# Attention as one pipeline of 16 units inside a macaron block: single-bank maxima, stacks stored ready-made, preparation spread over the units

## The diff under test

The attention's engine programs are rewritten around one loop over U = -1 ... 15.

- A maximum tile fills one bank and is reduced alone (128x512). The tiles run 40 steps ahead of the scores (one unit and `LEAD` = 8 steps), in a ring of three banks (0 to 2), which the transposed maxima join as a 33rd item of every unit. `mx` is double.
- The columns of a unit's queries and keys are sorted by the parity of the head. The parts are stored into DRAM row by row in the layout of the stacks (12 stores of 64 partitions for a unit, each high part twice), and a stack is loaded by four DMAs instead of fourteen; the zero row for the maxima lies in DRAM from the start.
- Batches 0 and 1 are prepared in front of the loop. Later preparations and all projections but the last stand at given steps of the units: batch b's query and key parts in unit 2b - 3, its values in unit 2b - 2; the projection of batch b and its norm and logits in unit 2b + 2, its ranks and slots in unit 2b + 3. They share banks 3 and 7; scores keep banks 4 and 5, the values bank 6.
- The normalised rows of batches 2 to 7 before the attention and of batches 0 to 6 after it are made by ACT instead of DVE, and both transposed copies (`xT`) and both `osb` copies of those batches too. They have buffers of their own in the second weights of the last three experts, which are loaded again before the second expert stage.

```diff
-    qk_dram = nc.dram_tensor("qk_parts", [2, 4, P, S], F32, kind="Internal").ap()
+    qk_dram = nc.dram_tensor("qk_stacks", [2, 2, 2, 2, 3 * DH + 1, PAIRS, S], F32, kind="Internal").ap()
...
-        mx = sb("mx", [P, 32])
+        mx = sb("mx", [P, 2, 32])
...
+        scratch = w2s[:, E - 3:E].rearrange("p e c d -> p (e c d)")
+        xn_n = scratch[:, 0:TPB * D].rearrange("p (i d) -> p i d", d=D)
+        xn_r = scratch[:, TPB * D:TPB * (D + DX)].rearrange("p (i d) -> p i d", d=DX)
...
+        NU = 2 * B
+        LEAD = 8
+        STORES = 16 * 12
+        LOADS = 16 * 4
...
         def sp_parts(eng, b, c):
...
+            from_ = parts_of(b, c)
+            for n, (hi_rows, lo_rows) in enumerate((((0, 1), (2,)), ((0, 2), (1,)))):
+                for lo, rows in enumerate((hi_rows, lo_rows)):
+                    eng.wait_ge((s_hi, s_lo)[lo], 4 * b + 2 * c + n + 1)
+                    for row in rows:
+                        for par in range(2):
+                            eng.dma_start(stack_rows(b, c, n, row, par), from_[64 * par:64 * par + 64, 2 * n + lo, :].bitcast(F32)
+                                          ).then_inc(s_part, 16)
+            eng.wait_ge(s_part, STORES * (2 * b + c + 1))
...
+        def sp_stack(eng, b, c):
...
+            for par in range(2):
+                p0 = 64 * par
+                eng.dma_start(qst[p0:p0 + 3 * DH + 1, ubuf(U)].bitcast(F32), qk_dram[b % 2, c, 0, par]
+                              ).then_inc(s_ld[ubuf(U)], 16)
+                eng.dma_start(k_by_parity[p0:p0 + 3 * DH, ubuf(U), par].bitcast(F32),
+                              qk_dram[b % 2, c, 1, par, 0:3 * DH]).then_inc(s_ld[ubuf(U)], 16)
...
+        def ring_free(eng, h):
+            U, r = divmod(h - 3, 33)
+            if h < 3:
+                return
+            if r == 2:
+                if U >= 1:
+                    eng.wait_ge(s_mev, U)
+            else:
+                eng.wait_ge(s_red, 32 * U + (r if r < 2 else r - 1) + 1)
...
+        def pe_max(eng, U, s):
...
+            ring_free(eng, 33 * U + (s if s < 2 else s + 1))
+            pair, par, qt = s // 8, s % 2, (s % 8) // 2
+            nc.tensor.matmul(ps[:, max_bank(U, s), :], qst[:, ubuf(U), pair, qt * P:(qt + 1) * P],
+                             kst[:, ubuf(U), 2 * pair + par, :], start=True, stop=True).then_inc(s_mm, 1)
...
+        def dve_max(eng, U, s):
...
+            col = 16 * (s % 2) + s // 2
+            nc.vector.tensor_reduce(mx[:, U % 2, col:col + 1], ps[:, max_bank(U, s), :], AXX, ALU.max
+                                    ).then_inc(s_red, 1)
...
+        def pe_unit(eng, U):
+            scored = 0 <= U
+            pr, vv, pj, rt = prepared(U), valued(U), projected(U), routed(U)
+            for s in range(32):
+                V, t = divmod(32 * (U + 1) + s + LEAD, 32)
+                if V < NU:
+                    pe_max(eng, V, t)
+                if s == 25 and U + 1 < NU:
+                    pe_max_row(eng, U + 1)
+                if scored:
+                    pe_score(eng, U, s)
+                    if s in (10, 18, 26):
+                        for m in (0, 1):
+                            pe_pv(eng, U, (s - 10) // 4 + m)
...
+                if vv is not None:
+                    if s == 0:
+                        eng.wait_ge(s_at, 2 * U - 1)
+                        pe_v(eng, 0, A_BANK)
...
+                if pj is not None:
+                    if s == 8:
...
+                        pe_attnT(eng, pj, 0, T_BANK)
+                    if s == 9:
+                        pe_attnT(eng, pj, 1, A_BANK)
+                    if s in (11, 12):
+                        pe_project(eng, pj, s - 11, T_BANK)
+                    if s in (14, 15):
+                        pe_project(eng, pj, s - 12, A_BANK)
...
+                if pr is not None:
+                    if s == 11:
+                        eng.wait_ge(s_at, 2 * U)
+                        pe_norm(eng, npr, pr, xn_n, chunks=(0,), banks=(A_BANK, T_BANK))
...
+                    if s in (14, 15):
...
+                        pe_qk(eng, 0, 0, s - 14, A_BANK)
+                    if s in (16, 17):
+                        pe_qk(eng, 0, 1, s - 16, T_BANK)
+                    if s in (19, 20):
+                        eng.wait_ge(s_lo, 4 * pr + 1)
+                        pe_qk(eng, 1, 0, s - 19, A_BANK)
+                    if s in (22, 23):
+                        eng.wait_ge(s_lo, 4 * pr + 2)
+                        pe_qk(eng, 1, 1, s - 22, T_BANK)
...
+        def act_unit(eng, U):
...
+            for s in range(32):
+                if scored:
+                    act_exp(eng, U, s)
...
+                if U + 1 < NU and s == 26:
+                    act_max_row(eng, U + 1)
...
-            attention(eng, prep, unit, project)
+            sp_first(eng)
+            for U in UNITS:
+                sp_unit(eng, U)
+            all_sent(eng, r1, B - 2)
+            for e in range(E - 3, E):
+                eng.dma_start(w2s[:, e:e + 1], w2_rows[:, e:e + 1]).then_inc(s_w, 16)
+            sp_result(eng, B - 1)
```

More of the change, by code:

```diff
@@ L105, in macaron_kernel @@
         probs_flat = probs[:].rearrange("p r s -> p (r s)")
+        part_first = [probs_flat[:, n * 4 * S:(n + 1) * 4 * S].rearrange("p (n s) -> p n s", n=4).bitcast(F32R)
+                      for n in range(3)]
         xn0 = [probs_flat[:, n * TPB * DX:(n + 1) * TPB * DX].rearrange("p (i d) -> p i d", d=DX) for n in range(4)]
@@ L245, in macaron_kernel @@
         s_spare = sem("spare_tile_written")
-        s_x1 = sem("x1_loaded")
+        s_x1 = [sem(f"x1_loaded{n}") for n in range(3)]
+        s_zrow = sem("zero_rows_stored")
         s_res = sem("residual_placed")
@@ L253, in macaron_kernel @@
         s_part = sem("parts_stored")
-        s_ld = [sem(f"stack_loaded{c}") for c in range(2)]
+        s_ld = [sem(f"stack_loaded{n}") for n in range(3)]
         s_bias = sem("out_bias_added")
@@ L678, in macaron_kernel, with xbuf, vbuf, ubuf @@
         e0, e1 = expert_engines(x0, r0), expert_engines(x1, r1)
-        def pool_early(eng, b):
-            pool_norm(eng, npr, b)
+        NU = 2 * B
+        LEAD = 8
+        STORES = 16 * 12
+        LOADS = 16 * 4
+        def xbuf(b):
+            return b % 3
+        def vbuf(b):
+            return b % 2
+        def ubuf(U):
+            return U % 3
+        def parts_of(b, c):
+            return part if b >= 2 or 2 * b + c == 0 else part_first[2 * b + c - 1]
+        def prepared(U):
+            b = (U + 3) // 2
+            return b if U % 2 and 2 <= b < B else None
+        def valued(U):
+            b = (U + 2) // 2
+            return b if U % 2 == 0 and 2 <= b < B else None
+        def projected(U):
+            return (U - 2) // 2 if U % 2 == 0 and U >= 2 else None
+        def routed(U):
+            return (U - 3) // 2 if U % 2 and U >= 3 else None
+        def dve_nmr(eng, n, b):
+            eng.wait_ge(n.rstd, b + 1)
+            nc.vector.scalar_tensor_tensor(nmr[:], mv[:, :, 0], -1.0, rstd[:], ALU.mult, ALU.mult
+                                           ).then_inc(n.nmr, 1)
+        def act_rows(eng, n, b, xn, tiles):
+            eng.wait_ge(n.nmr, b + 1)
+            for i in tiles:
+                nc.scalar.activation(xn[:, i, 0:D], x[:, xbuf(b) * TPB + i, :], ACT.Identity,
+                                     bias=nmr[:, i:i + 1], scale=rstd[:, i:i + 1]).then_inc(n.xn, 1)
+        def act_norm_chunk(eng, n, b, c, bank):
+            eng.wait_ge(n.tp, 2 * b + c + 1)
+            nc.scalar.copy(xT[:, c, :], ps[:, bank, :]).then_inc((n.ev0, n.ev1)[c], 1)
+        def pool_bias(eng, b):
             eng.wait_ge(npr.xn, TPB * b + TPB)
@@ L686, in pool_early @@
                                     ).then_inc(s_bias, 1)
[L688 to L758, removed]
-                mm.then_inc(s_v, 1)
@@ L775, in sp_stack, with pe_qk @@
-        def sp_stack(eng, b, c, u3):
-            if not isinstance(b, int) or 2 * b + c >= 3:
-                eng.wait_ge(s_sc, 32 * (2 * b + c - 2))
-            k_by_parity = kst[:].rearrange("p u (g r) s -> p u r g s", r=2)
[L779 to L786, removed]
+        def pe_qk(eng, c, n, k, bank):
+            mm = nc.tensor.matmul(ps[:, bank, :], wqkv[:, k, n, P * c:P * c + P], xT[:, k, :],
+                                  start=(k == 0), stop=(k == DC - 1))
+            if k == DC - 1:
+                mm.then_inc(s_qk, 1)
@@ new lines, in pe_v, with act_hi @@
+        def pe_v(eng, i, bank):
+            for k in range(DC):
+                mm = nc.tensor.matmul(ps[:, bank, (i % 2) * D:(i % 2) * D + D], xT[:, k, i * P:(i + 1) * P],
+                                      wqkv[:, k, 2, :], start=(k == 0), stop=(k == DC - 1))
+            if i % 2:
+                mm.then_inc(s_v, 1)
+        def act_hi(eng, b, c, n, bank):
+            eng.wait_ge(s_qk, 4 * b + 2 * c + n + 1)
+            if n == 0 and b >= 2:
+                eng.wait_ge(s_part, STORES * (2 * b + c))
```

(281 more changed lines are left out.)

470 lines of the change are left out of this document (192 added, 278 removed).

## What the kernel has to compute

```python
def attn(X, W_qkv, b_qkv, W_out, b_out):          # 16 heads of width 16
    qkv = (einsum('bse,ef->bsf', X, W_qkv) + b_qkv).reshape(B, S, 16, 48)
    q, k, v = split(qkv, 3, axis=-1)
    a = softmax(einsum('bqhd,bkhd->bhqk', q, k) / sqrt(16), axis=-1)
    out = einsum('bhqk,bkhd->bqhd', a, v).reshape(B, S, 256)
    return einsum('bse,ef->bsf', out, W_out) + b_out

def ffn(x, Wg, W1, W2):                           # 8 experts, 2 of them per token
    probs = softmax(xt @ Wg); topw, topi = top_k(probs, 2); topw /= sum(topw)
    y = relu(xt @ W1[e]) @ W2[e]                  # for each expert e
    return sum over the two experts of topw * y

x = x + 0.5 * ffn(layernorm(x))
x = x + attn(layernorm(x))
x = x + 0.5 * ffn(layernorm(x))
```

## The kernel as it stood

| | before |
|---|---|
| median of 3 runs | 1499.18 us |
| the profiled execution's own time | 1500.72 us |
| its span | 1498.7 us |
| busy PE / PEld | 1276.3 / 801.0 us |
| busy DVE / ACT / POOL | 783.0 / 495.3 / 410.3 us |
| maxima, DVE (128x1024, 256 of them) | 307.9 us, 1220 ns each |
| exponentials, ACT (128x512, 512 of them) | 283.9 us, 597 ns each |
| DMA | 127.68 MB in 102884 packets |

### Its profile

How to read it: one execution, slowest core, us unless ns; L and a number is a source line. 1 busy time by engine, 2 the same in 40 slices (tenths; PEclk the granted TensorE clock), 3 DMA queues, 4 the chain that set the end, 5 groups by cost and what they waited for, 6 DMA issues and landing times.

```text
span 1498.7 us, 22578 instructions
## 1 busy us (share of the span) xinstructions
PE 1276.3 (85%) x5748; PEld 801.0 (53%) x5749; DVE 783.0 (52%) x2038; ACT 495.3 (33%) x931; POOL 410.3 (27%) x328
## 2 busy tenths in 40 slices
PE   4452999999975789999899989898887499999997
PEld 4341666666652344545454555454443266666665
DVE  6553333333333566767767676767572333333333
ACT  3000222222210055554545454545554022222221
POOL 3666333433330000020202120201020333333333
PEclk9999999999996599999999999999999599999999
DMA  9724343434435352434343444333210334434343
GB/s 317 249 82 125 61 64 63 66 65 63 66 48 115 76 99 59 73 97 100 100 100 100 100 100 83 77 90 75 63 36 22 86 58 66 65 64 63 64 65 44
DMA packets 102884, 127.68 MB, mean 85 GB/s; under 512 B 16288, under 2 KB 75680, under 8 KB 102560
## 3 DMA queue, kind: packets, MB, share of 16 engines
q1 hardware_dynamic: 73808, 89.08, 24.3%
q0 software_dynamic: 27456, 36.46, 15.0%
q10 hardware_dynamic: 1552, 1.34, 0.4%
HBM read 64.83 MB, written 63.87 MB: 86 GB/s over the span
## 4 chain that ended last, share of the span: by engine, by line
PE 70%; DVE 11%; POOL 6%; issue 5%; DMA 4%; SPq 1%; ACT 1%; ACTq 0%; DVEq 0%; POOLq 0%
PE ps L584 17%; PE ps L602 16%; PE ps L861 7%; PE ps L798 7%; PE ps L809 5%; POOL xs_lists L454 5%; PE ps L593 4%; DVE mx L959 4%; PE ps L749 4%; DMA qst<-mT 2%; PE ps L575 2%; PE ps L1022 2%; PE ps L757 2%; PE ps L328 2%; DVE parts L312 1%
## 5 line engine op out<-in xcount | busy, mean ns | idle before, releaser
L959 DVE TENSOR_REDUCE mx<-ps 128x2 f32<-128x1024 f32 x256 | 307.9, 1220 | 99.8 <-PE ps L798 99.6
L909 ACT ACTIVATE probs<-ps 128x512 f32<-128x512 f32 x512 | 283.9, 597 | 220.1 <-PE ps L861 210.4
L584 PE MATMUL ps<-w1s,xT 128*128 x576 | 275.8, 602 | 0.6 <-ACT xT L615 0.4
L798 PE MATMUL ps<-kst,qst 128*128 128x512 f32 x512 | 228.9, 465 | 54.5 <-DMA qst<-mT 20.8
L602 PE MATMUL ps<-w2s,osb 128*128 x1152 | 272.2, 379 | 0.0
L861 PE MATMUL ps<-qst,kst 128*128 128x512 f32 x512 | 224.7, 443 | 9.0 <-ACT probs L909 7.2
L602 PEld LDWEIGHTS ps<-w2s,osb 128*128 128x128 f32 x1152 | 207.8, 190 | 22.4
L629 DVE COPY osb<-ps 128x512 f32<-128x512 f32 x144 | 99.6, 692 | 212.3 <-PE ps L593 212.3
L798 PEld LDWEIGHTS ps<-kst,qst 128*128 128x128 f32 x512 | 101.5, 203 | 153.8 <-DVE mx L959 83.4
L670 POOL DMA_INDIRECT out<-attn,tidx x72 | 112.0, 1556 | 192.0 <-DMA out<-attn,tidx 174.4
L670 POOL DMA_INDIRECT x_after_ffn<-attn,tidx x72 | 111.5, 1549 | 190.1 <-DMA x_after_ffn<-attn,tidx 174.6
(11 more groups left out here) (133 smaller groups left out, 1046.3 us busy)
## 6 DMA issues: line engine op xcount, KB each, us to landing
parts<-xs_lists SPq DMA_DIRECT2D x144, 130.0 KB, 2.1
qk_parts<-parts SPq DMA_DIRECT2D x64, 256.0 KB, 4.2
qst<-qk_parts SPq DMA_DIRECT2D x96, 128.0 KB, 4.3
kst<-qk_parts SPq DMA_DIRECT2D x96, 128.0 KB, 6.7
x<-in_L_attn_X SPq DMA_DIRECT2D x8, 512.0 KB, 4.1
w1s<-in_L_ffn_W SPq DMA_DIRECT2D x8, 512.0 KB, 6.6
w2s<-in_L_ffn_W SPq DMA_DIRECT2D x8, 512.0 KB, 7.8
x_after_ffn<-x SPq DMA_DIRECT2D x8, 512.0 KB, 6.6
```

Source lines behind the costliest of these rows:

```text
L584: mm = nc.tensor.matmul(ps[:, 2 + w, :], xsT[:, w, c * P:(c + 1) * P], w1s[:, ds(e, 1), c:c + 1, :].rearrange("p a b f -> p (a b f)"), sta ...
L798: return nc.tensor.matmul(ps[:, s % 4, :], qst[:, u3, pair, qt * P:(qt + 1) * P], kst[:, u3, 2 * pair + par, :], start=True, stop=True)
L909: nc.scalar.activation(probs[:, (32 * ubuf(b, c) + s) % PSLOTS, :], ps[:, 4 + s % 2, :], ACT.Exp, scale=LOGIT_SCALE).then_inc(s_exp, 1)
L959: nc.vector.tensor_reduce(dst, ps[:, bk:bk + 2, :].unsqueeze(2), AXX, ALU.max).then_inc(s_red, 1)
```

## Measured

The edit cost 7.3% of the run time.

The kernel after takes 1608.28 us in the median of 4 runs (1607.58 to 1611.9), before 1499.26 us in the same comparison: a ratio of 1.0733, interval 1.0709 to 1.0757. It is 109 us slower.

What follows compares the result with a forecast made beforehand. The prediction took the attention to be bound by sequential work, not one engine's rate. Six full batches saving 7 us each give 42; the ends save more, the front returns some: net 47 us, hence 1,452 us, range 1,400 to 1,492.

Steps and rivals of the forecast that it cites:

- the front gives some of that back: Before the attention loop: two preparations and twelve stores per unit return part of a few microseconds saved at the ends; unpriced separately.
- The strongest way to be wrong that the prediction named: Attention: single-bank maxima and inserted work break PE-DVE-ACT steps; batch 84 us, front 8 us longer, about 1,519 us; slower 0.11.
- the exponentials would go on through the preparation: Middle of the attention: exponentials continue during preparation, where 22.2 us of preparation and projection had none under way.
- The full batch of 75 us: Middle of the attention: a full batch falls from 82.0 to 75 us; six full batches save 42 us.
- the term for stalls: Full attention batch: stalls add up because queues are two and three banks deep; 67 us floor, 75 us expected.
- PE's work at 67 us: Full attention batch: value, query, key and projection products, maxima, scores, transposes, logits and ranks together set a 67 us floor.
- That wait: Attention batch: PE's wait for the negated maxima's DMA, put at 4.8 us on the chain, should go.
- The prediction's opening: Middle of the attention: the 82.0 us batch is bound by what stands one after another, not one engine's rate.
- the 22.2 us: Attention batch before the change: preparation and projection with no exponential under way, 22.2 of 82.0 us.
- the expert stages did not move: Expert stages: the prediction claimed they do not change.
- a single-bank maximum: DVE in the attention: 670 ns each, 64 per batch instead of 32 double ones of 1,220 ns.
- the terms for the engines' work: Full attention batch: PE needs 67 us, DVE 57 and ACT 48.

## Afterwards

### Why the prediction was wrong

I had forecast 1,452 us (1,400 to 1,492); the kernel after took 1,608 us.

**The main cause: stores whose form kept the DMA engines at a quarter of their time.** The change lays the stacks out in DRAM with stores whose source is 64 partitions but whose destination is described as four pairs times sixteen rows. While only they run, the DMA share (the mean over the sixteen engines) is 0.22 to 0.24 and the rate 66 to 94 GB/s. The same twelve stores of 128 KB, described on both sides as 64 pieces, ran at a share of 0.81 and 178 GB/s, and with nothing but that order of the columns changed the kernel took 1495.2 us instead of 1608.3. That the pieces were also contiguous there is not what did it: with the pieces again 8 KB apart, but still in one loop of 64, the kernel took 1494.9 us at a share of 0.80. The Trainium skill, DMA: Bandwidth & Descriptors, section "Why a DMA increments its semaphore by 16 and not by 1", has the rule: the number of engines is the largest one up to 16 that divides the slowest dimension of both access patterns. For 64 and 4 that gives 4 of 16, and the trace agrees with a share of 0.24 in the 10.5 us in which only these stores ran. The profile does not tell the engines apart, and no run tried another number than four.

**The step that failed: "the front gives some of that back", and no price at all for the stores in the batches.** The prediction counted the stores (twelve for a unit, which is half a batch), set only a few microseconds against them in the front, where the first two batches are prepared, and nothing in the six later preparations. In the trace each set took some 19 us: in the first preparing unit from the first issue at 610.1 to the release at 629.3 us. Six times ACT stood 12 us before the parts of a batch's second half (71.7 us), with the exponentials behind it in its program, and the first exponential came 36.7 us later than before. These two make up 108 us of the 111.5 between the spans. The strongest way to be wrong that the prediction named (84 us for a batch and 8 us in the front) had the engines' steps and the front in it, not the stores, and priced the front at less than a quarter of what it cost. Against the forecast, a batch took 95.1 us on average instead of 75; six times 20 us and the 37 us of the front account for the 156 us by which it missed.

**That the exponentials would go on through the preparation** held for the products and not for the parts: one buffer serves both halves of a batch, so the preparation is only as asynchronous as its stores are fast. A second buffer alone is no cure. With the slow stores kept and buffers of their own for the parts, the kernel took 1543.8 us; ACT's waits and the loss in the front were gone, but PE waited 68.9 us for the key stacks, which those stores feed. Fast stores and own buffers together gave 1469.3 us, 26 us less than fast stores alone.

**The full batch of 75 us was too low as well: the term for stalls was mis-sized.** The sum had PE's work at 67 us and allowed 8 us for stalls. With stores and buffers both mended, a full batch took 81.7 us, against 82.0 before. The 67 holds: by the chain of that batch a maximum or a score takes 0.23 us, a value group 1.84, each of 16 groups of products 0.86 and each of ten groups of transposes 0.44, and with the rest of PE's work I estimate 66 us from these. So the stalls were 15 us and not 8, and they were hardly fewer than before. PE was idle for 7.7 us of the batch, before for 7.5. Of those 7.5 us, 3.4 were the DMA of the negated maxima:

```profile
PE ps L798 <- DMA qst<-mT: 3.4, 1, 3.4
```

That wait did go, as forecast; in its place PE waits for DVE and ACT before inserted pieces (1.8 us before the projection's transposes, 2.3 us for maxima while DVE does the routing, 1.9 us for copies of `xT`). About 3 us more are matmuls at a lower granted clock, 0.92 over that unit: behind the waits around the routing a value group took 3.12 instead of 1.84 us. The rest of the 15 us lies in smaller gaps. The prediction's opening, that the stretch is bound by what stands one after another and not by one engine's rate, misled here: in the 22.2 us that it counted as preparation and projection PE was busy for 20.8, so putting them beside the exponentials moved PE's work and saved little of it. No run isolates the round trips through DVE and ACT; this part is read from the trace alone. What that run won over the kernel before is 17.3 us in the front (first exponential at 511.8 instead of 529.1 us) and 11.6 us from the first to the last exponential (605.3 instead of 616.9).

**What held:** the expert stages did not move; a single-bank maximum took 685 ns, where I had estimated 670; DVE needed 55.8 and ACT 47.4 us in a batch, against 57 and 48 forecast. So the terms for the engines' work were right, the term for the DMA was missing, and the one for stalls was half of what it should have been. Without the slow stores the change would have been nearly neutral as written: a ratio to before of 0.9967, interval 0.9946 to 0.9989, with 83.2 us for a batch.

### What to carry to other kernels

When a change rearranges a transfer, price it by the form it gets and not by its bytes: a destination with four entries outermost held the rate at 66 to 94 GB/s, and the same bytes written in one loop of 64 pieces went at 175 to 178. In this profile that showed as a DMA share that stayed flat at 0.24 while engines waited. A second buffer in front of a slow transfer moves much of the wait to its next reader: it won 64 us of the 109, and PE then waited 68.9 us for the stacks. And work that the busiest engine does is not saved by putting it beside something else: ask first for how long that engine is idle in the stretch (here 1.4 of 22.2 us).

### What the runs showed of the hardware

Placing 2 KB writes 8 KB apart in DRAM cost nothing against one contiguous 128 KB block (1494.9 and 1495.2 us, 175 and 178 GB/s in the same stretch). In both, SP issued a store about every 0.7 us; a faster stream was not tried. In the kernel after, 10.5 us with PE nearly idle went with a mean granted clock of 0.70 in that stretch, and a preparing unit had 0.84 as a whole, where its even neighbour had 0.98. Right behind that wait a group of 16 value matmuls took 3.18 us on PE's timeline, where others of that kernel took 1.91: a slow transfer so also made the matmuls behind it slower.
